# First pair's copies ahead of the weight loads, the ternary weights prepared in the first pair, rows of the last stage normalised by ScalarE

### Which function is being tuned?

```python
def weight_quant(w):
    scale = jnp.clip(jnp.mean(jnp.abs(w)), EPS, None)
    q = jnp.clip(jnp.round(w / scale), -1.0, 1.0) * scale
    return _ste(w, q)
...
def hbitlinear(x, w, bits):
    xq = act_quant(fwht(x), bits)
    wq = weight_quant(w)
    return jnp.einsum('bsd,fd->bsf', xq, wq)
...
x = x + jnp.tanh(g_xattn[0]) * _L0_xattn_ref(_layernorm(x, axis=-1), ctx_2048, ...)
x = x + jnp.tanh(g_ffn[0]) * _L0_ffn_ref(_layernorm(x, axis=-1), ...)
x = x + jnp.tanh(g_xattn[1]) * _L1_xattn_ref(ctx_2048, ctx_2048, _layernorm(x, axis=-1), ...)
x = x + jnp.tanh(g_ffn[1]) * _L1_ffn_ref(_layernorm(x, axis=-1), L1_ffn_w_up, L1_ffn_w_down)
return x
```

### What does the change do?

The first pair is projected in the order x, k, q, v instead of x, q, k, v. SyncE sends the copies of k, then those of q, and only then the first expert weights and the loads of gates, `wup`, `wdown`, `wo`. The zero stores are cut into eight (five blocks each), one in step 12 of each pair. The sums, scales and rounding of the ternary weights leave the opening and GpSimd: they run in steps 9 to 14 of the first pair on ScalarE, TensorE and VectorE. In the last stage the row normalisation `xm` moves from VectorE (`rows4`, subtract and multiply) to ScalarE (scale and bias, with a new `shift` from VectorE for each half of the batches).

```diff
--- before.py
+++ after.py
@@ -35,7 +35,7 @@
 EW1 = KC * 2 * INTER
 EW = EW1 + (INTER // P) * D
 BLK = (B * S * TOPK + E * (P - 1)) // P
-FILL = 10
+FILL = 5
 EARLY = 8
 WCH = EW // 4
 GT = 4
@@ -136,6 +136,7 @@
          (15, "turn", -1), (15, "v", None), (16, "out", -1)]
 PLACED = 16 * (SLOTS + 4)
 PROJ = [what for _, what, rel in ORDER if rel is None]
+START = ["x", "k", "q", "v"]
 PAIRS = B // 2
 
 
@@ -149,7 +150,7 @@
 
 
 INDEX = {}
-for _what in PROJ:
+for _what in START:
     INDEX[_what, 0] = len(INDEX)
 FIRST = {}
 for _j in range(PAIRS + 1):
@@ -539,16 +540,6 @@
                 sp.dma_start(dst, src).then_inc(kv_weights_loaded, 16)
             sp.dma_start(mask8[:].bitcast(U32), t["mask"]).then_inc(mask_loaded, 16)
             sp.dma_start(X[:, 2:B, :], x_in[:, 2:B, :]).then_inc(x_loaded, 16)
-            for dst, src in ((gates[:], t["gates"]), (wo[:], chunks(t["wo"])),
-                             (tern32[:, 0, :].rearrange("p (c n) -> p c n", c=KC), chunks(t["wup"])),
-                             (tern32[:, 1, :].rearrange("p (c n) -> p c n", c=F2 // P), chunks(t["wdown"]))):
-                sp.dma_start(dst, src).then_inc(setup_loaded, 16)
-            load_w(0, 0, wstage)
-            load_w(1, 1, wstage)
-            sp.wait_ge(filled, 2)
-            for n in range(0, BLK, FILL):
-                sp.dma_start(x_rows.rearrange("(n p) d -> p n d", p=P)[:, n:min(n + FILL, BLK), :],
-                             zeros[:].unsqueeze(1).to_broadcast([P, min(FILL, BLK - n), D])).then_inc(zero_rows, 16)
 
             def pack_k(idx):
 
@@ -556,11 +547,14 @@
                 for slot, part in enumerate((khi, khi, klo)):
                     sp.dma_start(kst[slot:P:SLOTS, :, :], part[0:G * HD, :]).then_inc(k_packed, 16)
 
-            def place(par, packed):
+            def place_q(par):
 
                 for slot, part in enumerate((qhi, qlo, qhi)):
                     sp.dma_start(qst[par][slot:P:SLOTS, :, :, :], part[:]).then_inc(placed, 16)
                 sp.dma_start(qst[par][MAX_ROW:P:GROUP_ROWS, :, :, :], zeros[0:16, :].bitcast(F16)).then_inc(placed, 16)
+
+            def place_k(par, packed):
+
                 sp.wait_ge(k_packed, packed + 16 * (SLOTS - 1))
                 for q in range(4):
                     at_q = slice(q * GROUP_ROWS, (q + 1) * GROUP_ROWS)
@@ -569,7 +563,16 @@
             sp.wait_ge(filled, 10)
             sp.wait_ge(kst_clear, 1)
             pack_k(INDEX["k", 0])
-            place(0, 0)
+            place_k(0, 0)
+            sp.wait_ge(small_free, INDEX["q", 0] + 1)
+            place_q(0)
+            load_w(0, 0, wstage)
+            load_w(1, 1, wstage)
+            for dst, src in ((gates[:], t["gates"]),
+                             (tern32[:, 0, :].rearrange("p (c n) -> p c n", c=KC), chunks(t["wup"])),
+                             (tern32[:, 1, :].rearrange("p (c n) -> p c n", c=F2 // P), chunks(t["wdown"])),
+                             (wo[:], chunks(t["wo"]))):
+                sp.dma_start(dst, src).then_inc(setup_loaded, 16)
 
             def pair(j, jr):
                 def max_rows(b, u, par, idx):
@@ -582,7 +585,12 @@
                     if s == 11 and jr + 1 < PAIRS:
                         if jr > 0:
                             sp.wait_ge(st_done, j * 16)
-                        place((jr + 1) % 2, (j + 1) * (16 * (SLOTS - 1)))
+                        place_q((jr + 1) % 2)
+                        place_k((jr + 1) % 2, (j + 1) * (16 * (SLOTS - 1)))
+                    if s == 12 and jr < PAIRS:
+                        blocks = FILL if jr + 1 < PAIRS else BLK - FILL * (PAIRS - 1)
+                        sp.dma_start(x_rows.rearrange("(n p) d -> p n d", p=P)[:, bass.ds(j * FILL, blocks), :],
+                                     zeros[:].unsqueeze(1).to_broadcast([P, blocks, D])).then_inc(zero_rows, 16)
                     for what, rel, idx, i in items_at(j, jr, s):
                         if what == "max":
                             max_rows(2 * j + rel, rel % 2, (2 * jr + rel) // 2 % 2, idx)
@@ -711,15 +719,6 @@
 
             mask_qk(0, 0)
             mask_qk(1, 1)
-
-            pool.wait_ge(mean_done, 2)
-            for i in range(2):
-                w = tern32[:, i, :]
-                pool.tensor_scalar(w, w, winv[:, i:i + 1], MAGIC, ALU.mult, ALU.add).then_inc(tern_ready, 1)
-                pool.wait_ge(tern_ready, 3 * i + 1)
-                pool.tensor_scalar(w, w, MAGIC, 1.0, ALU.subtract, ALU.min).then_inc(tern_ready, 1)
-                pool.wait_ge(tern_ready, 3 * i + 2)
-                pool.tensor_scalar(wtern[:, i, :], w, -1.0, None, ALU.max).then_inc(tern_ready, 1)
 
             def pair(j, jr):
                 for s in range(16):
@@ -828,19 +827,25 @@
                 else:
                     a.activation(khi[:], M[:, 0:2 * S], ACT.Copy).then_inc(hi_ready, 1)
 
-            for what in PROJ:
+            for what in START:
                 split(what, 0, 0, INDEX[what, 0], INDEX[what, 0])
                 if what == "x":
                     wq_high()
-                if what == "q":
+                if what == "k":
                     a.wait_ge(mask_loaded, 16)
                     a.activation(mask[:], mask8[:], ACT.Copy, scale=MASKED).then_inc(act_setup, 1)
-            a.wait_ge(setup_loaded, 64)
-            a.activation(gates[:], gates[:], ACT.Tanh).then_inc(act_setup, 1)
-            for i in range(2):
-                if i:
-                    a.wait_ge(act_setup, 5)
-                a.activation(trash[:], tern32[:, i, :], ACT.Abs, accum_out=wsum[:, i:i + 1]).then_inc(act_setup, 1)
+            def weight_sums():
+                a.wait_ge(setup_loaded, 64)
+                a.activation(gates[:], gates[:], ACT.Tanh).then_inc(act_setup, 1)
+                for i in range(2):
+                    if i:
+                        a.wait_ge(act_setup, 5)
+                    a.activation(trash[:], tern32[:, i, :], ACT.Abs, accum_out=wsum[:, i:i + 1]).then_inc(act_setup, 1)
+
+            def weight_steps():
+                a.wait_ge(mean_done, 2)
+                for i in range(2):
+                    a.activation(tern32[:, i, :], tern32[:, i, :], ACT.Identity, scale=winv[:, i:i + 1], bias=c32[:, C_MAGIC:C_MAGIC + 1]).then_inc(tern_ready, 1)
 
             def pair(j, jr):
                 for s in range(16):
@@ -850,6 +855,10 @@
                     for what, rel, idx, i in items_at(j, jr, s):
                         if what in PROJ:
                             split(what, (jr + 1) % 2, j + 1, idx, i)
+                    if jr == 0 and s == 9:
+                        weight_sums()
+                    if jr == 0 and s == 12:
+                        weight_steps()
                     te, tr = j * 16 + (s - LAG_T), jr * 16 + s - LAG_T
                     if 0 <= tr < B * G:
                         a.wait_ge(st_done, te + 1)
@@ -966,7 +975,19 @@
             meet(a, conv_done)
 
 
+            def rows4(b, u):
+                bs = bass.ds(b, 1)
+                a.activation(xm[u][:], X[:, bs, :].rearrange("p a d -> p (a d)"), ACT.Identity, scale=rstd[:, bs], bias=shift[:, bs]).then_inc(xm_ready, 1)
+
             def step(n, nr):
+                if nr == 0:
+                    a.wait_ge(shift_ready, 2)
+                    rows4(0, 0)
+                b, u, br = tile_of(n, nr, -1)
+                if 0 <= br < B:
+                    if br >= B // 2:
+                        a.wait_ge(shift_ready, 3)
+                    rows4(b, u)
                 b3, u3, br3 = tile_of(n, nr, 3)
                 if 0 <= br3 < B:
                     a.wait_ge(h_full, b3 + 1)
@@ -1048,7 +1069,7 @@
             def finish(what, par, p, pr, idx, i):
 
                 M = small_bank(i)
-                v.wait_ge(hi_ready, p * len(PROJ) + PROJ.index(what) + 1)
+                v.wait_ge(hi_ready, p * len(PROJ) + (PROJ if pr else START).index(what) + 1)
                 if what == "x":
                     v.scalar_tensor_tensor(xlo[:], M, XS, xhi[:], ALU.mult, ALU.subtract).then_inc(small_free, 1)
                 elif what == "q":
@@ -1062,18 +1083,28 @@
 
             v.tensor_copy(kst[:].rearrange("p t s -> p (t s)"), c32[:, C_LESS:C_LESS + 1].to_broadcast([P, 4 * S])).then_inc(kst_clear, 1)
             v.wait_ge(filled, 10)
-            for what in PROJ:
+            for what in START:
                 finish(what, 0, 0, 0, INDEX[what, 0], INDEX[what, 0])
                 if what == "x":
                     wq_low()
             v.wait_ge(x_loaded, 16)
             row_stats(2, B - 2)
             row_means(2, B - 2)
-            v.wait_ge(mean_done, 1)
-            ch.link(v.tensor_scalar(wscale[:], ps[:, 4, 0:2], EPS_Q, None, ALU.max))
-            v.reciprocal(winv[:], wscale[:]).then_inc(mean_done, 1)
             rsqrt(2, B - 2)
             v.scalar_tensor_tensor(shift[:, 2:B], mv[:, 2:B, 0], -1.0, rstd[:, 2:B], ALU.mult, ALU.mult).then_inc(shift_ready, 1)
+
+            def weight_scales():
```

(46 more changed lines are left out.)

### Where does the old version spend its time?

One profiled execution on the slowest core, in us unless ns is written; L12 is line 12 of the kernel. 1 busy time (PEld: TensorE's weight loads), 2 busy tenths in 40 slices (PEclk: granted clock), 3 DMA queues, 4 the chain that ended last, 5 costly groups with the idle time before them and its releaser, 6 DMA issues.

```text
span 808.5 us, 19442 instructions
## 1 busy us (share of the span) xinstructions
PE 695.8 (86%) x6011; PEld 470.7 (58%) x6012; DVE 539.8 (67%) x1175; ACT 437.9 (54%) x862; POOL 357.4 (44%) x344
## 2 busy tenths in 40 slices
PE   3189999999998679988999999998998899557775
PEld 2057767767765535554666666665656799334443
DVE  4488878887885774542444444433777888889895
ACT  3148878887887433433555555554343433136664
POOL 3726565666566017700244444424670575223332
PEclk9599999999999578998999999999999999759998
DMA  9733223322310004411344444435552360000001
GB/s 300 275 111 100 81 85 110 89 86 84 110 42 3 21 17 157 152 34 36 98 146 158 160 146 161 160 131 188 204 195 84 122 198 1 0 1 14 21 31 41
DMA packets 60451, 83.97 MB, mean 104 GB/s; under 512 B 7922, under 2 KB 45554, under 8 KB 60404
## 3 DMA queue, kind: packets, MB, share of 16 engines
q1 hardware_dynamic: 57332, 74.98, 29.2%
q0 software_dynamic: 3072, 8.39, 3.0%
HBM read 49.01 MB, written 29.10 MB: 97 GB/s over the span
## 4 chain that ended last, share of the span: by engine, by line
PE 58%; DVE 18%; issue 10%; ACT 6%; DMA 2%; DVEq 2%; SPq 1%; POOL 1%; ACTq 1%; POOLq 0%; PEldq 0%; PEld 0%
PE ps L1583 6%; PE ps L1584 6%; PE ps L1585 6%; PE ps L1640 5%; PE ps L1712 4%; PE ps L1641 4%; PE ps L1642 4%; PE ps L1713 2%; DVE smax L1106 2%; PE ps L1652 2%; PE ps L1512 2%; PE ps L1527 2%; PE ps L1496 2%; PE ps L1514 2%; PE ps L1528 2%
## 5 line engine op out<-in xcount | busy, mean ns | idle before, releaser
L710 POOL TENSOR_TENSOR plo<-probs,phi 128x512 f16<-128x512 f32 x96 | 114.8, 1206 | 79.6 <-ACT probs L861 78.9
L1223 DVE SCALAR_TENSOR_TENSOR act<-ps,sil 128x512 f32<-128x512 f32 x71 | 49.0, 690 | 124.7 <-ACT sil L890 124.7
L890 ACT ACTIVATE sil<-ps 128x512 f32<-128x512 f32 x71 | 42.3, 596 | 107.7 <-PE ps L1642 63.6
L761 POOL TENSOR_TENSOR kvs<-wstage 128x512 f32<-128x512 f32 x32 | 39.0, 1220 | 130.7 <-DMA wstage<-in_keys 83.4
L1106 DVE TENSOR_REDUCE smax<-ps 128x4 f32<-128x512 f32 x128 | 85.8, 682 | 15.9 <-PE ps L1514 15.6
L858 ACT ACTIVATE phi<-ps 128x512 f16<-128x512 f32 x128 | 77.6, 606 | 33.1 <-PE ps L1528 31.8
L1227 DVE TENSOR_TENSOR alo<-act,ahi 128x512 f16<-128x512 f32 x71 | 61.4, 865 | 30.6 <-ACT ahi L896 30.6
L861 ACT ACTIVATE probs<-ps 128x512 f32<-128x512 f32 x128 | 77.4, 604 | 1.5 <-POOL plo L710 1.4
L896 ACT ACTIVATE ahi<-act 128x512 f16<-128x512 f32 x71 | 44.7, 630 | 51.4 <-DVE act L1223 50.9
L1512 PE MATMUL ps<-mqk,c 128*128 128x512 f16 x128 | 49.3, 385 | 21.3 <-issue 16.6
L1640 PE MATMUL ps<-whi,xshi 128*128 x156 | 60.4, 387 | 3.9 <-DVE xslo L1282 3.9
(11 more groups left out here) (252 smaller groups left out, 2082.8 us busy)
## 6 DMA issues: line engine op xcount, KB each, us to landing
wstage<-in_experts SPq DMA_DIRECT2D x32, 384.0 KB, 3.2
kv_rows<-kvs SPq DMA_DIRECT2D x32, 384.0 KB, 2.5
kv<-kv_rows SPq DMA_DIRECT2D x16, 768.0 KB, 4.4
xs<-x_rows SPq DMA_DIRECT2D x39, 128.0 KB, 2.1
y_rows<-ys SPq DMA_DIRECT2D x39, 128.0 KB, 1.7
x_rows<-zeros SPq DMA_DIRECT2D x3, 1280.0 KB, 12.8
wstage<-in_experts SPq DMA_DIRECT2D x16, 192.0 KB, 2.4
ctxT<-in_ctxT SPq DMA_DIRECT2D x8, 256.0 KB, 2.6
```

Source lines behind the costliest of these rows:

```text
L710: pool.tensor_tensor(plo[:, tr % 4, :], probs[:, tr % 2, :], phi[:, tr % 4, :], ALU.subtract).then_inc(plo_ready[0], 1)
```

### How fast was the old version?

| what | value |
|---|---|
| time, median of 3 runs | 809.28 us (807.98 to 811.31) |
| time of the profiled execution | 810.35 us |
| its span | 808.5 us |
| busy TensorE / VectorE / ScalarE / GpSimd | 695.8 / 539.8 / 437.9 / 357.4 us |
| mean granted clock of TensorE | 0.94 |
| zero stores into `x_rows`, 1280 KB each (the last 1152 KB) | issued from 13.44 us, 12.8 us to landing |
| projections of the first pair done on TensorE | 18.54 us |
| first maximum of scores on VectorE | 39.90 us |
| last stage | from about 703 us to the end |

### Did it help?

Change in run time: -1.5%.

Over four runs of each, the changed kernel took 798.09 us (794.0 to 799.64) and the kernel before 810.06 us (807.98 to 811.31). The ratio is 0.9848, with a 95% interval of 0.9823 to 0.9873, so the change brings 1.5% (1.3 to 1.8%), 12.3 us of 810.06.

A forecast was written before the change was run, and what follows sets the result against it. Bounds: the opening up to the first maximum, held by zero stores ahead of the copies, and the last stage, held by VectorE. 809.3 - 12.2 + 3 - 5 = 795 us, 8 in 10 between 789 and 801.

The forecast's parts named there:

- First step: Opening: first maximum moves from 39.90 to about 27.7 us, VectorE's 10.2 us of statistics starting near 17.5; gives 12.2 us.
- the forecast (24.5 against 27.7): Opening: a score could run near 24.5 us, but VectorE's statistics put the first maximum at about 27.7 us.
- Second step: First pair: ternary-weight passes on ScalarE and VectorE, and stores sharing the DMA queue, hand back 3 us.
- a share for the stores: First pair: the zero stores share the ternary weights' DMA queue, charged within the 3 us handed back.
- Third step: Last stage: row normalisation's 926 ns leaves VectorE; only part returns, 0.35 us a step over 15 steps, 5 us.
- the wait that I named: Last stage: VectorE then waits for ScalarE's r2, which follows the ReLU, which follows TensorE; leaves 0.35 us a step.
- The way to the slower side: Opening copies land behind X's load, stores delay seven pairs over 1.5 us each, ScalarE delays the ReLU: 814 us (slower: 0.04).

### Why was the prediction right, and where its terms were off?

**The main cause.** The kernel gains because the 5.1 MB of zero stores left the opening. With this alone, and everything else as before, the kernel took 800.01 us, 1.1% under before, where the full change brings 1.5%; with the stores put back into the opening of the changed kernel, behind the copies, it took 811.66 us, 0.3% over before, although all else of the change was in place. The second cause is the row normalisation, which left VectorE in the last stage: put back there, the kernel took 802.86 us instead of 798.09, and its last stage 103.10 us instead of 98.49. The two parts together, without the rest, took 796.76 us, 1.6% under before, so the new order of projections and copies and the moved ternary weights show no gain of their own.

**Direction and total.** I forecast 795 us, between 789 and 801; 798.09 was measured. The gain was forecast as 14 us and is 12.3. The total is nearer than its terms, because two errors in the first pair have opposite signs, and that is luck: the first maximum came 3.15 us earlier than forecast, and the first pair gave back over 4 us more.

**First step: the first maximum moves from 39.90 to 27.7 us, worth 12.2 us, and VectorE's statistics end last, not the copies.** It moved to 24.55, 15.35 us earlier. In this execution the statistics did end last: the score was complete at 23.90 and the maximum came within 0.1 us of `shift`, VectorE's last operation on them. But in the traces of four other kernels with this order of opening the score came last, and the maximum waited 0.29 to 0.46 us for it; the two paths end nearly together, which the forecast (24.5 against 27.7) did not have. Two sizes were off. The statistics began at 16.20, not 17.5. And I took their length, 10.2 us, from the trace of before, where it held something that the change removes: two operations of 14 columns took 0.91 and 0.89 us instead of 0.17, while GpSimd's rounding passes ran, and two small operations for the weight scales stood among them. Without them the same chain took 8.43 us (16.20 to 24.63). With the stores alone moved and GpSimd's passes left where they were, it took 10.2 us again (18.63 to 28.81).

**Second step: the first pair gives 3 us back.** This is the term that was mis-sized: of 15.35 us, 8.08 were left at the end of attention, so 7.3 us went back. I had counted the passes of the ternary weights and a share for the stores. The passes cost about 3.5 us: with them left out it took 12.95 us instead of 16.47 from SyncE's copies of k for the second pair (step 8 of the first) to the load of the third pair's context. What I missed was the queue right behind the copies: 2 MB of weight chunks and setup loads now stand ahead of the second pair's context, whose projection waited 2.49 us, and of the third weight chunk, for which ScalarE waited 3.30 us; by those copies of k the lead had shrunk from 15.35 to 12.20 us. With the setup loads moved to step 5 of the first pair that stretch got about 3 us back, but the sums of the ternary weights then waited 7.5 us for their loads, and the kernel took 800.06 us. About 0.6 us of the 7.3 stays unassigned. The stores in the pairs, which I also charged, cost nothing that shows: from the third to the eighth context load it was 137.15 us before (62.11 to 199.26) and 136.87 us after (54.32 to 191.19).

**Third step: the last stage gives 5 us, 0.35 us a step, as VectorE then waits for ScalarE.** Measured: 4.46 us, and 0.39 us a step (5.22 to 4.83). So 0.39 of the 926 ns taken off VectorE reached the time, but the wait that I named is the smallest part of the rest: VectorE waited 0.08 us a step for ScalarE's `r`. A small operation of VectorE now takes 458 ns instead of 198, as it ends with GpSimd's pass, and 0.21 us a step is a wait for VectorE's own result, a gap that the row operation used to fill. These are readings of the trace; no run took one of them away. The size was near by luck, then, and its reason was not the one that showed. ScalarE took the new operation, 605 ns and not 0.55 us, mostly in what had been its wait ahead of the ReLU, which fell from 0.80 to 0.40 us a step.

**What I had not counted.** Between the end of attention and the last stage 1.74 us of the lead went, in this execution. Of that 1.5 us lie where the convolution starts: from the ninth load of a convolution kernel to the tenth it took 14.01 us before (621.71 to 635.72) and 15.49 us after (614.03 to 629.52). The clock of TensorE tells it, from the busy times by stretch of before

```profile
632.00:638.00 6.00, 5.38 (x33) 4.79 (x32) 4.80 (x5) 3.83 (x11) 3.78 (x3) 1.00 0.20 45
```

and of after:

```profile
624.00:630.00 6.00, 5.38 (x25) 4.54 (x24) 4.49 (x4) 2.79 (x10) 2.77 (x2) 0.72 0.01 3
```

A granted clock of 0.72 is a stretch spent partly at the lower level of 1.2 GHz. TensorE had been busy 4.20 of the 6 us before that stretch in both. In the profiled executions of the six other kernels, four of which have the changed order of opening, the same distance was 13.99 to 14.02 us, so it is most likely of this execution and not of the change; why the clock fell there stays open. The profiled execution was the slowest of the four, 799.64 us against 794.0 for the fastest.

**The way to the slower side** was that the copies would land behind the load of X and free little. They did not: the first was issued at 12.96 us and the score ran 9.9 us later. Nor did the stores delay the later pairs by 1.5 us each, as the account of the context loads shows. The 814 us of that case was not added up from its terms; seven delays of 1.5 us alone make 10.5 us.

### What carries over to other kernels?

A transfer that nobody needs for hundreds of microseconds can still cost most of its length if it stands in the queue ahead of, or right behind, the copies that the first work waits for (here 13 us of stores: 10 us faster with them moved out, 13.6 us slower with them back); look at what fills the DMA engines in a stretch, not only at who issues, and spread it over a stage where they have room (0.39 busy from 52 to 80 us here). An earlier first instruction is not an earlier end: with the stores back, a first maximum 14.9 us sooner ended in a kernel no faster than before, so follow a lead through milestones until it stops changing, and read nothing from differences that kernels with the same code up to that point also show (up to 2.25 us here). When the length of a chain is taken from a trace, ask which part of it belongs to work that the change itself moves away.

### What did the runs show of the hardware?

VectorE's time for one and the same operation depends on what GpSimd does beside it. In the last stage of before, VectorE's row operation on 128x256, and GpSimd's subtraction:

```profile
743.73 0.40 DVE L1017 TENSOR_SCALAR xm<-X,mv,rstd 128x256 f32 x1
...
753.94 0.94 DVE L1017 TENSOR_SCALAR xm<-X,mv,rstd 128x256 f32 x1
```

```profile
742.51 1.15 POOL L804 TENSOR_TENSOR sqlo<-sq,sqhi 128x512 f16<-128x512 f32 x1
...
753.57 1.15 POOL L804 TENSOR_TENSOR sqlo<-sq,sqhi 128x512 f16<-128x512 f32 x1
```

At 743.73 GpSimd had finished (743.66) and the operation took 0.40 us; at 753.94 GpSimd was at work until 754.72, and it took until 754.88. In the first of these steps VectorE had not been spared: its operation just before took 1.14 us instead of 0.15 and ended 0.03 us after GpSimd's.

```profile
742.55 1.14 DVE L1396 TENSOR_TENSOR cols<-cols  x1
```

In the opening of before, the operation on 14 columns at 25.56 us, which took 0.91 instead of 0.17, ended at 26.47, just after GpSimd's pass of 25.32 to 26.44; another at 26.71 took 0.89 and ended inside a GpSimd pass that is shown until 30.17, so there the ends do not match. The Trainium skill, in "SBUF — State Buffer", section "Who interferes with whom", says that VectorE's two-port modes and GpSimd share a pair of ports, that whoever starts first holds it for the whole instruction, and that the other is blocked rather than slowed. The row operation at 753.94 and the one at 25.56 agree in that they ended 0.16 and 0.03 us after the GpSimd pass that had started before them; but 0.16 us is less than the 0.40 us of the row operation alone, so it is not shown that all of it was held back, and the one at 26.71 does not show it.

With the row operation on ScalarE, GpSimd's pass meets the next small operation of VectorE instead:

```profile
751.09 0.49 DVE L1441 SCALAR_TENSOR_TENSOR cols<-cols,upc 128x1 f32 x1
```

```profile
750.41 1.16 POOL L803 TENSOR_TENSOR sqlo<-sq,sqhi 128x512 f16<-128x512 f32 x1
```

It ended at 751.58, GpSimd's at 751.57. So the move took 926 ns off VectorE in place of the 0.40 us that the operation takes when left alone, and part of that wait came back 0.26 us long on another operation.

The zero stores ran at about 385 GB/s, slice after slice (377 to 394 in most).
